# The last layer's first rounds take one token half alone, gated before the attention's other batch is done

## What was changed

Half 0 gets its norm, logits, gates and shared expert while batch 1's attention runs; the first four rounds take their half 0 units, then their half 1 units, and half 1's gating stands between the first units of the stream. The square root on ScalarE and the reciprocal on VectorE of the last norm become three Newton steps on GpSimd from a seed made with integer arithmetic. Several PSUM banks, the selection buffers (two become six) and the waits are laid anew.

```diff
-NSILU, NUP, NDOWN, NHW, NH1 = 8, 4, 5, 2, 4
+NSILU, NUP, NDOWN, NHW, NH1, NSEL = 8, 4, 5, 2, 4, 6
 LEAD1, CATCH_UP = 7, range(2, 10)
-GATE_SETS = ((0, 3), (3, 6), (6, 8))
-SIGMOID_ORDER = (1, 2, 0)
+HEAD1 = NUP
+HALVES = ((0, NT // 2), (NT // 2, NT))
+UNIT1 = [(r, half, pair) for half in range(2) for r in range(HEAD1) for pair in (0, 2)]
+UNIT1 += [(r, half, pair) for r in range(HEAD1, ROUNDS1) for half in range(2) for pair in (0, 2)]
+LAST1 = {r: w for w, (r, _, _) in enumerate(UNIT1)}
+RSQRT_SEED = 0x5F3759DF
...
+        def group_bank(n):
+
+            return 0 if n < 6 else n
+
+        OUTPUT_BANK, PROJECT_BANK, ROWS_BANK = (1, 6), (1, 7), (1, 7)
+        SHARED_GATE_BANK, SHARED_DOWN_BANK = (5, 7), (4, 7)
+
         def last_in_bank(i):
 
             return max((j for j in range(i) if head_bank(j) == head_bank(i)), default=-1)
@@ -352,9 +369,16 @@
             t, g = divmod(n - NT, GROUPS)
             return NT // B + t, g, 1, 6 + n % 2
 
-        def logits_bank(k):
-
-            return 2 + k
+        LOGITS_BANK = (2, 6)
...
             def load_sel(r):
                 if r < 2:
                     sp.wait_ge(s0.c_ready, s0.units // s0.batch)
+                elif r < NSEL:
+                    sp.wait_ge(conv_done, 1)
                 else:
-                    sp.wait_ge(l1_gates, 2 * (r - 1))
-                sp.dma_start(sel[r % 2][:, :], sel1_in[r, :, :].bitcast(BF16)).then_inc(l1_sel_loaded[r % 2], 16)
+                    sp.wait_ge(l1_gates, LAST1[r - NSEL] // 2 + 1)
+                sp.dma_start(sel[r % NSEL][:, :] if r % NSEL < 2 else sel[r % NSEL], sel1_in[r, :, :].bitcast(BF16))\
+                    .then_inc(l1_sel_loaded[r % NSEL], 16)
 
             for r in range(2):
                 load_weights(r)
+            for r in range(NSEL):
                 load_sel(r)
-            for r in range(2, NUP + 2):
+            for r in range(2, ROUNDS1):
                 load_weights(r)
-            for r in range(2, ROUNDS1):
-                if r + NUP < ROUNDS1:
-                    load_weights(r + NUP)
-                load_sel(r)
+                if r >= NSEL:
+                    load_sel(r)
...
+            def inverse_std(half):
+
+                t0, t1 = HALVES[half]
+                var, y, sq = half_var[:, half, :], rstd[:, t0:t1, :].rearrange("p n o -> p (n o)"), newton[:, half, :]
+                pool.wait_ge(var_ready, 5 + half)
+                step(pool.tensor_scalar(var, mv[:, t0:t1, 1:2].rearrange("p n o -> p (n o)"), EPS, None, ALU.add))
+                step(pool.tensor_scalar(y.bitcast(I32), var.bitcast(I32), -0.5, float(RSQRT_SEED), ALU.mult, ALU.add))
+                step(pool.tensor_scalar(var, var, -0.5, None, ALU.mult))
+                for i in range(3):
+                    step(pool.tensor_tensor(sq, y, y, ALU.mult))
+                    step(pool.tensor_tensor(sq, sq, var, ALU.mult))
+                    step(pool.tensor_scalar(sq, sq, 1.5, None, ALU.add))
+                    last = pool.tensor_tensor(y, y, sq, ALU.mult)
+                    if i < 2:
+                        step(last)
+                last.then_inc(rstd_ready, 1)
...
             for r in range(2, NUP):
                 split1(r)
+            inverse_std(0)
+            gate_rests(0)
+            inverse_std(1)
             rows_low()
-            gate_rests()
+            gate_rests(1)
             for r in range(NUP, ROUNDS1):
...
-            act.wait_ge(oT_psum, 2)
-            act.activation(oT[:, T:2 * T], bank[1], ACT.Copy).then_inc(oT_ready[1], 1)
-
-            act.preload_act_table(ACT.Sqrt)
-            for half in range(2):
-                ln_std_half(3, half)
-            full_then_high(3, 2)
-            act.preload_act_table(ACT.Sigmoid)
-
-            for k in SIGMOID_ORDER:
-                t0, t1 = GATE_SETS[k]
-                act.wait_ge(logits1, k + 1)
-                if k == 0:
-                    act.wait_ge(keys_ready, 1)
-                act.activation(prob1[:, t0:t1, :],
-                               bank[logits_bank(k)][:, 0:(t1 - t0) * E1].rearrange("p (n e) -> p n e", e=E1),
-                               ACT.Sigmoid).then_inc(prob_ready, 1)
-            act.preload_act_table(ACT.Silu)
-
-            def prob_high(k):
-                t0, t1 = GATE_SETS[k]
-                act.wait_ge(prob_ready, SIGMOID_ORDER.index(k) + 1)
+
+            def rows_high(half):
...
+            rows_high(0)
+            act.preload_act_table(ACT.Sigmoid)
+            act.wait_ge(pv_done, B * GROUPS)
+            sigmoids(0)
+            prob_high(0)
+            act.preload_act_table(ACT.Silu)
...
-            for k in range(len(GATE_SETS)):
-                prob_high(k)
             for h in range(2 * LEAD1):
                 silu1(h)
-                if h in (2, 4, 6):
-                    prob_middle(h // 2 - 1)
-                if h == 7:
-                    shared_silus()
-            copy_combT()
+                if h == 1:
+                    act.wait_ge(oT_psum, 2)
+                    act.activation(oT[:, T:2 * T], bank[OUTPUT_BANK[1]], ACT.Copy).then_inc(oT_ready[1], 1)
+                    prob_middle(0)
+                    shared_silus(0)
+                if h == 11:
+                    rows_high(1)
+            copy_combT(0, 2, 3, 2)
             for k in range(UNITS1 // 2):
                 for i in range(max(ups_before(k + 1) - ups_before(k), 2)):
                     if ups_before(k) + i < ups_before(k + 1):
                         silu1(ups_before(k) + i)
                     if i < 2:
                         high1(2 * k + i)
+                    if k == 0 and i == 1:
+                        act.preload_act_table(ACT.Sigmoid)
+                        sigmoids(1)
+                        prob_high(1)
+                        act.preload_act_table(ACT.Silu)
+                    if k == 1 and i == 1:
+                        prob_middle(1)
+                        shared_silus(1)
+                    if k == 3 and i in (1, 2):
+                        copy_combT(1, 2 * (i - 1), 7, 2 + i)
...
+            def normalise_last(half):
+                dve.wait_ge(rstd_ready, half + 1)
+                scale_rows(resid, range(*HALVES[half]))
+
+            def rows_full(half):
+
+                dve.wait_ge(xT_psum, 5 + half)
+                dve.tensor_copy(xT[:, half * HALF:(half + 1) * HALF], bank[ROWS_BANK[half]]).then_inc(xT_ready[half], 1)
+
+            def rows_low():
+
+                dve.wait_ge(xT_hi_ready, 5)
+                dve.tensor_tensor(xT_lo[:, 0:HALF], bank[ROWS_BANK[0]], xT_hi[:, 0:HALF].bitcast(F32), ALU.subtract)\
+                    .then_inc(rows_lo_ready[0], 1)
...
-                if i % HG == HG - 1 and i >= H + HG:
-                    copy_group(i // HG - 1)
-                if i % HG == 0 and i >= 3 * HG:
+                if i % HG == 0 and 3 * HG <= i <= 5 * HG:
                     normalise_group(i // HG - 3)
                 if NAT + NT + 2 <= i < NAT + NT + 2 + GROUPS:
                     g = i - NAT - NT - 2
@@ -1022,67 +1085,71 @@
                 if i == H + 1:
                     step(dve.tensor_tensor(resid[:, :, :], resid[:, :, :],
                                            rows[:, BO:BO + P].unsqueeze(1).broadcast_to([P, NT, P]), ALU.add))
-                if i == TURN0 + 1:
-                    dve.wait_ge(oT_psum, 1)
-                    dve.tensor_copy(oT[:, 0:T], bank[1]).then_inc(oT_ready[0], 1)
-                if i == TURN0 + 4:
-                    add_half(0, 1, proj_done, 1)
-            normalise_group(B * GROUPS - 3)
-            copy_group(B * GROUPS - 1)
-            normalise_group(B * GROUPS - 2)
-            normalise_group(B * GROUPS - 1)
+            normalise_group(3)
+            copy_group(4)
+            dve.wait_ge(oT_psum, 1)
+            dve.tensor_copy(oT[:, 0:T], bank[OUTPUT_BANK[0]]).then_inc(oT_ready[0], 1)
+            add_half(0, PROJECT_BANK[0], proj_done, 1)
             statistics_half(0)
-            add_half(1, 0, proj_done, 2)
-
-
-            statistics_half(1)
-            for half in range(2):
-                normalise_half(3, half)
-            dve.wait_ge(xT_psum, 6)
-            dve.tensor_copy(xT[:, HALF:2 * HALF], bank[1]).then_inc(xT_ready[1], 1)
-
-            def choose(k):
-
-                t0, t1 = GATE_SETS[k]
-                dve.wait_ge(logits1, k + 1)
-                if k > 0:
-                    dve.wait_ge(prob_ready, k)
-                dve.tensor_scalar(key1[:, t0:t1, :],
-                                  bank[logits_bank(k)][:, 0:(t1 - t0) * E1].rearrange("p (n e) -> p n e", e=E1),
-                                  SIG_LOW, SIG_HIGH, ALU.max, ALU.min).then_inc(keys_ready, 1)
-                dve.wait_ge(keys_ready, k + 1)
-                for t in range(t0, t1):
+            copy_group(5)
+            normalise_group(4)
+            copy_group(6)
+            normalise_last(0)
+            rows_full(0)
+            rows_low()
+            normalise_group(5)
```

(229 more changed lines are left out.)

119 lines of the change are left out of this document (42 added, 77 removed).

## What the kernel has to compute

```python
x = x + _L1_xattn_ref(_layernorm(x), ctx, ctx, Wq, bq, Wk, bk, Wv, bv, Wo, bo)   # 16 heads of 8, 77 keys
...
x = _layernorm(x).reshape(-1, H)
probs = jax.nn.sigmoid(x @ router_w.T + expert_bias)
top_w, top_idx = jax.lax.top_k(probs, 8)
top_w = 2.5 * top_w / (jnp.sum(top_w, axis=-1, keepdims=True) + 1e-09)
combine = zeros.at[tokens, top_idx].set(top_w)
h1 = jax.nn.silu(jnp.einsum('th,eih->eti', x, w_gate))
routed = jnp.einsum('eti,ehi->th', h1 * combine.T[:, :, None], w_down)
shared = jax.nn.silu(x @ w_gate_shared.T) @ w_down_shared.T
out = residual + routed + shared
```

## Where the time went without the edit

| | us |
|---|---|
| median of three runs (lowest to highest) | 463.54 (463.34 to 464.06) |
| profiled execution, its own time | 463.06 |
| span of its profile | 461.3 |
| TensorE / VectorE / ScalarE / GpSimd busy in the span | 410.4 / 382.0 / 261.0 / 190.5 |
| stretch 180 to 185: TensorE / VectorE / ScalarE busy, granted clock | 3.24 / 2.30 / 2.18, 0.86 |
| stretch 185 to 190: the same | 4.88 / 4.29 / 1.52, 0.50 |
| stretch 210 to 215: the same | 2.99 / 2.90 / 2.73, 0.93 |
| stretch 230 to 300: the same | 67.28 / 67.13 / 43.24, 0.98 |
| stretch 300 to 400: the same | 100.00 / 93.30 / 67.61, 1.00 |

### Its profile

The page is one execution under the profiler, slowest core; times in us unless marked ns, Lnnn a source line. Parts: engine busy times, 40 slices in busy tenths (PEclk is TensorE's granted clock), DMA queues, the critical chain, the costliest instruction groups (busy, mean ns, idle before and its releaser), DMA issues.

```text
span 461.3 us, 5801 instructions
## 1 busy us (share of the span) xinstructions
PE 410.4 (89%) x1830; PEld 289.9 (63%) x1830; DVE 382.0 (83%) x542; ACT 261.0 (57%) x403; POOL 190.5 (41%) x152
## 2 busy tenths in 40 slices
PE   0389999997477998998998999999999999999995
PEld 0387777774244434665776677777777777777773
DVE  0888988889796565866999999999999999987785
ACT  1146544443158374676664477666676666666662
POOL 3271154359937700283053444455555555500000
PEclk9959999999678599798998999999999999999999
DMA  3510121103020200001011111111111111000001
GB/s 103 199 34 1 35 66 40 35 1 97 4 88 0 69 23 2 1 0 47 3 50 49 48 50 48 50 48 50 48 46 32 27 44 51 5 4 3 2 0 46
DMA packets 11623, 17.86 MB, mean 39 GB/s; under 512 B 3892, under 2 KB 7884, under 8 KB 11596
## 3 DMA queue, kind: packets, MB, share of 16 engines
q1 hardware_dynamic: 11596, 17.53, 12.9%
HBM read 17.00 MB, written 0.52 MB: 38 GB/s over the span
## 4 chain that ended last, share of the span: by engine, by line
PE 74%; DVE 15%; issue 4%; ACT 4%; DMA 2%; SPq 0%; DVEq 0%; ACTq 0%
PE psum L1143 22%; PE psum L1144 19%; PE psum L1145 19%; DVE xn L795 3%; PE psum L1452 3%; PE psum L1334 2%; PE psum L1365 2%; DMA shifted<-x 2%; DVE stats L783 1%; DVE nmax L976 1%; PE psum L1307 1%; DVE h_lo L926 1%; DVE stacks L1110 1%; PE psum L1236 1%; PE psum L1343 1%
## 5 line engine op out<-in xcount | busy, mean ns | idle before, releaser
L1143 PE MATMUL psum<-xT_hi,w_hi 128*128 128x512 f32 x224 | 96.2, 429 | 1.7 <-ACT silu_out L744 1.6
L1144 PE MATMUL psum<-xT_lo,w_hi 128*128 128x512 f32 x224 | 90.3, 403 | 0.0
L1145 PE MATMUL psum<-xT_hi,w_lo 128*128 128x512 f32 x224 | 90.2, 403 | 0.0
L477 POOL TENSOR_TENSOR w_hi<-raw,const 128x512 fp32r<-128x512 f32 (+1 forms) x36 | 38.2, 1061 | 112.4 <-PE psum L1145 110.2
L1110 DVE TENSOR_TENSOR stacks<-hw,stacks 128x1024 fp32r<-128x1024 f32 x40 | 60.2, 1504 | 0.8
L1143 PEld LDWEIGHTS psum<-xT_hi,w_hi 128*128 128x128 f32 x224 | 42.9, 192 | 23.4 <-issue 9.1
L750 ACT ACTIVATE stacks<-hw 128x1024 fp32r<-128x1024 f32 x40 | 42.3, 1057 | 23.2 <-DVE hw L1104 23.2
L480 POOL TENSOR_TENSOR w_lo<-raw,w_hi 128x512 fp32r<-128x512 f32 (+1 forms) x36 | 53.8, 1494 | 2.8
L1145 PEld LDWEIGHTS psum<-xT_hi,w_lo 128*128 128x128 f32 x224 | 43.1, 193 | 10.4
L1144 PEld LDWEIGHTS psum<-xT_lo,w_hi 128*128 128x128 f32 x224 | 43.2, 193 | 7.7 <-issue 0.2
L1143 PE MATMUL psum<-stacks,h_hi 128*128 128x512 f32 x96 | 38.6, 402 | 0.6 <-DVE stacks L1110 0.6
(11 more groups left out here) (226 smaller groups left out, 866.3 us busy)
## 6 DMA issues: line engine op xcount, KB each, us to landing
raw<-w_in SPq DMA_DIRECT2D x20, 512.0 KB, 3.6
raw<-w_in SPq DMA_DIRECT2D x8, 384.0 KB, 3.1
par<-split_in SPq DMA_DIRECT2D x1, 801.0 KB, 6.9
sel<-sel_in SPq DMA_DIRECT2D x20, 32.0 KB, 3.4
resid<-x SPq DMA_DIRECT2D x1, 512.0 KB, 5.5
out<-resid SPq DMA_DIRECT2D x2, 256.0 KB, 2.5
shifted<-x SPq DMA_DIRECT2D x2, 128.0 KB
conv_w_sb<-conv_w SPq DMA_DIRECT2D x1, 256.0 KB, 4.7
```

The costliest lines, as they stand in the source:

```text
L477: pool.tensor_tensor(high, full, const[:, ONES:ONES + 1].broadcast_to([P, width]), ALU.mult)\
L1143: mm(dst, wh, rh, start=start, stop=False)
L1144: mm(dst, wh, rl, start=False, stop=False)
L1145: return mm(dst, wl, rh, start=False, stop=stop)
```

## Forecast, written ahead of the run

No engine saturated; a serial chain of 34.9 us from attention's last values product to the first gate product bounds the last layer's opening. Gain 12 less 7 us paid, net 5 to 6: 457.8 us, range 451.5 to 463.0.

## Timing with the edit

Change in run time: +4.1%.

| | before | changed |
|---|---|---|
| median of the runs taken together, us | 463.80 | 483.09 |
| lowest to highest | 463.34 to 464.93 | 482.10 to 483.71 |
| span of the profile | 461.3 | 481.9 |
| TensorE / VectorE / ScalarE / GpSimd busy | 410.4 / 382.0 / 261.0 / 190.5 | 416.4 / 382.9 / 262.1 / 200.6 |

The ratio is 1.041 (95% interval 1.038 to 1.045): the change made the kernel 19.3 us slower. The busy times grew by less than that, 6.0 us on TensorE, 0.9 us on VectorE, 1.1 us on ScalarE and 10.1 us on GpSimd, so most of the loss is waiting.

What follows compares the result with a forecast made beforehand.

Steps and rivals of the forecast that it cites:

- The price of half 1's gating in the stream: Half 1's gating moved into the stream: about 5 us on TensorE, about 7 us on VectorE, the 7 paid nearly in full.
- these loads mostly hidden: The two extra table loads for half 1's sigmoid in the stream were expected to cost little visible time.
- The gain ahead of the first gate product: Last layer's opening: first gate product near 200.5 to 201 instead of 212.87, 12 us gained.
- The first up product: Last layer's first up product starts near 186.5 instead of 193.43, 7 us earlier.
- Half 0's rows: Half 0's rows, ahead of the first up product, transposed at about 181 instead of 187.17.
- statistics: Batch 0's projection comes two heads earlier, so its statistics stand at about 175.5.
- the Newton chain: Half 0's norm: 15 dependent operations of 128x4, bounded by 0.256 us for 128x64, cost 3.8 us.
- The terms that the forecast names, 8.4, 3.5 and 1.0 us: After the first up product: 12 up products 8.4; batch 1's turn, projection and shared product 3.5; one gates copy, half of 1.95.
- That the change would start half 0 sooner: Token half 0 starts while batch 1's attention still runs; first up product 7 us earlier.
- The other outcome that the forecast named: VectorE waits on Newton; half 1's sigmoid and table loads stall up products 6 to 7 us: 465 us; slower 0.12.

## Afterwards

### Why the prediction was wrong

The prediction was 457.8 us, 5 to 6 us faster; the kernel took 483.1 us, 19.3 us slower. The main cause is half 1's gating (logits, sigmoid, choice of eight, turned gates) in the middle of the first units of the stream. With that gating left out (half 1's tokens weighed with half 0's gates) and the rest of the change kept, the kernel took 461.7 us: 21.4 us hang on it. By the trace 19.2 us of the loss lie between the second and the fifth gate product, which take 36.5 us in place of 17.3.

**The price of half 1's gating in the stream, forecast 7 us, was about 21 us:** 21.4 with it left out, and 21.2 by the trace from the first to the fifth gate product (1.97 and 19.21; these also hold half 1's shared expert, which moved into the stream too). This is the larger of two failed steps, 14 us of the miss; the gain below is the other, 10 us. Either alone would have turned the sign: 12 less 21 is a loss, and so is 2 less 7. The forecast added up busy times, 7 us on VectorE, and took them for the price. As a busy time it was about right: without the gating VectorE was busy 6.2 us less. But each engine takes its queue in order, so the chain from logits to turned gates crosses TensorE, VectorE, ScalarE and GpSimd, and each crossing stops work that doesn't need it:

- At the fourth pair TensorE's turn of the gates stood ahead of up and down products, and waited 6.2 us for VectorE's last product of the choice, which itself stood behind two weighings, the shared sum and two low products. After the wait the granted clock was 0.50 (243 to 246 us), the lower of TensorE's two levels, 1.2 GHz, and the products started 0.43 us apart; where the clock was 1.00, 2.4 GHz (230 to 237 us), they start 0.23 us apart in the same trace. The stretch of 18 us from 237 us had 0.72 of full speed. With the turns moved one step later, the same work, the wait was 0.8 us, the clock of that stretch 1.00 and the kernel about 8.7 us faster (475.1 us).
- At the second pair ScalarE loaded the sigmoid's table and silu's again, 1.28 us each, with two activations and a copy between, and TensorE waited 3.4 us for the next silu. The forecast had these loads mostly hidden. Without the two loads, half 1's sigmoid replaced by silu, the kernel took 479.9 us, about 3.5 us less. The Trainium skill, "ScalarE: Activation LUTs", under "What ACT_TABLE_LOAD costs", gives about 1,283 ns for a load and about 1,380 ns of drain. This trace agrees on the load, 1.28 us; it shows no drain of that size beside it: the sigmoid starts 0.01 us after the load ends.
- About 9 us of the 21.4 are left for what was not taken apart: the logits in the first pair (2.0 us by the trace), VectorE's own work there, and half 1's smaller waits. This is a difference of two experiments from a third, not a measurement of its own; the three were not run combined. For these 9 us plain overload is not ruled out: VectorE's 6.2 us of work could be the larger part of them.

**The gain ahead of the first gate product, forecast 12 us, was 2.0 us** (0.3, 3.1 and 3.9 us in the profiles of three other runs that are the same program up to there). Two terms failed.

- The first up product was forecast at 186.5 us and came at 190.9. Half 0's rows were turned at 182.5, 1.5 us later than forecast: statistics 2.1 us late, the Newton chain 4.3 us for the 3.8 forecast, and VectorE quicker than assumed behind it. From the turn to the first up product it took 8.4 us, forecast 5.5. TensorE had idled 2.3 us for the rows, and its eight logits products took 2.50 us at a granted clock of 0.50 (187 to 190 us). They took 1.35 us in a run that kept only the rough first value of the Newton steps (478.6 us): there TensorE idled 0.25 us for the rows, and the granted clock from 177 to 191 us was 1.00 (0.69 in the changed kernel). The square root that Newton replaces took 0.30 us and a table load of 1.28 us that ran while TensorE projected. With the Newton steps alone put into it, the kernel before took 468.6 us, about 4 us more than without them.
- From the first up product to the first gate product the forecast had 14 to 14.5 us; the trace shows 20.0, and 19.4 in the kernel before. The terms that the forecast names, 8.4, 3.5 and 1.0 us, add up to 12.9 and not to 14. It counted 12 up products and not all 14, and left out half 0's turn of the gates and half 1's turn of the rows (1.07 and 0.69 us) and a wait of 1.5 us for a silu behind a table load; for the copy of the turned gates it had 1.0 us, which the copy took (1.02), but TensorE waited 2.1 us for it, since the copy itself stood behind a silu in ScalarE's queue. The chain of waits shows half 1's second Newton chain, 200.77 to 205.88, on the way to the first gate product; but with both chains cut to that first value the stretch was still 19.7 us, so the chain ran beside other work that takes as long, TensorE's products and the copies behind them.

**That the change would start half 0 sooner was right**, by 2.5 us at the first up product where 7 were forecast. The other outcome that the forecast named, stalls of 6 to 7 us by half 1's sigmoid and table loads in the stream, was right in part: the loads did stall TensorE, for about 3.5 us. It lacked the larger stall, the turn of the gates ahead of the products, and the lower clock behind a wait.

### What to carry to other kernels

When work is moved from a serial stretch into a full stream, price the chain and not the busy time: follow it from queue to queue, and ask at each crossing which later work of that engine it holds up. A step that waits belongs behind the products that are ready, as late as its first reader allows; the same steps in another place were worth 8.7 us here. And count the stretch that is to shrink by its parts, since the up products and the small products between them filled it before and after (19.4 and 20.0 us).

### What the runs showed of the hardware that was not expected

An operation on 128x4 elements took GpSimd 0.19 to 0.23 us, and with the step to the next one 0.28 us: hardly less than the 0.256 us of a cast of 128x64. One of the thirty took 1.05 us (timeline of the changed kernel):

```profile
201.78 1.15 DVE L1129 TENSOR_TENSOR parts<-turned,gate 128x1920 bf16<-128x1920 bf16 x1
...
201.94 1.05 POOL L576 TENSOR_TENSOR newton<-newton,half_var 128x4 f32<-128x4 f32 x1
```

It began while VectorE's product of two SBUF operands ran, and ended 0.06 us after it (202.99 and 202.93). The other way round, a low product of VectorE that takes 1.23 us elsewhere took 2.34 us beside GpSimd's weight splits:

```profile
234.51 1.30 POOL L504 TENSOR_TENSOR par_lo<-raw,par_hi 128x512 fp32r<-128x512 f32 x1
234.55 2.34 DVE L1177 TENSOR_TENSOR stacks<-hw,stacks 128x1024 fp32r<-128x1024 f32 x1
...
246.96 1.23 DVE L1177 TENSOR_TENSOR stacks<-hw,stacks 128x1024 fp32r<-128x1024 f32 x1 [4.16 <-ACT stacks L786]
```

The Trainium skill, "SBUF — State Buffer", under "SBUF: two separate sides", says that VectorE and GpSimd share a pair of ports as an exclusive lock: for a VectorE operation with two SBUF inputs against a GpSimd one that reads SBUF, whichever starts first keeps it for its whole instruction and the other blocks. Both places of this trace agree. Half 1's rests held GpSimd's next weight splits back to 230.58 us, and there they met VectorE's low products of the third pair. These two, 2.34 and 2.05 us, stand in VectorE's queue ahead of the product that TensorE waited 6.2 us for: about 1.9 us more than two of 1.23 us, an estimate from these rows. The meeting alone is not the cause of the loss: with half 1's gating left out four low products took 2.05 to 2.32 us beside weight splits, and the kernel was 21.4 us faster.
